# Shorter routing, half the scatters, earlier expert blocks and score heads in pairs, in a two-layer attention and FFN kernel

## The edit

Five things are changed together.

- Layer 0: for the four wide rows (`j < 4`) a unit is half the width of two heads instead of the whole width of one; only a unit that begins at column 0 is masked.
- Routing: the counts over earlier tiles and their total are summed by PE in PSUM (9 + 7 matmuls instead of 2 with the sums on VectorE), the running sum over experts is one scan instruction, the expert of each extra block is found on one partition each, and slot and weight are picked in one multiplication.
- Scatters: a token's row has two more columns, destination and weight, so that 32 scatters remain of 64, in four bursts of 8; VectorE rewrites these columns ahead of each burst.
- The first three steps of the expert blocks stand ahead of the last projection, on PE, ScalarE and VectorE.
- The last sum, `x_tok + mix1_b`, moves from GpSimd to VectorE.

```diff
 def units0(j):
-    size = 1 if j < 4 else 2 if j < 6 else 4
-    return [list(range(i, i + size)) for i in range(0, QUAD, size)]
+    w = (NT - j) * P
+    size = 2 if j < 6 else 4
+    cuts = [(0, w // 2), (w // 2, w)] if j < 4 else [(0, w)]
+    return [(list(range(i, i + size)), a, e) for i in range(0, QUAD, size) for a, e in cuts]
...
                 for h, j, a, e, at in score_spans(n):
                     rows = slice(64 * (h % 2), 64 * (h % 2) + STK)
-                    last = pe.matmul(psf[:, at + a:at + e], KT[rows, h // 2, j * P:(j + 1) * P],
+                    last = pe.matmul(psf[:, at:at + e - a], KT[rows, h // 2, j * P:(j + 1) * P],
                                      QT[rows, h // 2, j * P + a:j * P + e], start=True, stop=True)
...
-                pe.wait_ge(s0_mask, DONE0[R])
+                pe.wait_ge(s0_four, DONE0[R])
+                pe.wait_ge(s0_mask, MASKED0[R])
...
-                pe.matmul(o[:, 0:NT * NE], before[:], chosen, start=True, stop=True)
-                pe.matmul(o[:, NT * NE:2 * NT * NE], ones[:], chosen, start=True, stop=True).then_inc(rk_ps, 1)
+                pe.matmul(o[:, 0:NT * NE], before[:], chosen, start=True, stop=False)
+                for t in range(1, NT):
+                    pe.matmul(o[:, t * NE:NT * NE], ones[:], chosen[:, 0:(NT - t) * NE], start=False, stop=(t == NT - 1))
+                for t in range(NT):
+                    last = pe.matmul(o[:, NT * NE:(NT + 1) * NE], ones[:], r_m[:, t, :], start=(t == 0), stop=(t == NT - 1))
+                last.then_inc(rk_ps, 1)
...
-                    for t in range(1, NT):
-                        link(dve.tensor_tensor(r_a[:, t, :], r_a[:, t - 1, :], r_t[:, t - 1, :], ALU.add))
...
-                    for n, step in enumerate((1, 2, 4, 8, 16)):
-                        to = 2 + n % 2
-                        link(dve.tensor_copy(r_t[:, to, 0:step], r_t[:, at, 0:step]))
-                        link(dve.tensor_tensor(r_t[:, to, step:NE], r_t[:, at, step:NE], r_t[:, at, 0:NE - step], ALU.add))
+                    link(dve.tensor_tensor_scan(r_t[:, 2, :], r_t[:, 1, :], r_t[:, 1, :], 0.0, ALU.add, ALU.max))
...
-                    link(dve.tensor_tensor(over_at, iota[:, 0:NOVER].rearrange("p (b a) -> p b a", a=1).to_broadcast((P, NOVER, NE)),
-                                           r_t[:, 2:3, :].to_broadcast((P, NOVER, NE)), ALU.is_ge))
-                    link(dve.tensor_reduce(over_of[:], over_at, AX_X, ALU.add))
+                    link(dve.tensor_scalar(r_t[:, 3, :], r_t[:, 2, :], dist[:, 0:1], None, ALU.is_le))
+                    link(dve.tensor_reduce(over_of, r_t[:, 3, :], AX_X, ALU.add))
...
+                    k = part - 18 - 2 * TOPK
+                    if k >= 1:
+                        dve.wait_ge(x_sent, 16 * NT * k)
+                    link(dve.tensor_copy(slot_row[:, k, :], place_of[:, k, 0, :]))
+                    link(dve.tensor_scalar(xa[:, :, D].bitcast(U32), iota[:, k * NT:(k + 1) * NT], float(P), dist[:, 0:1],
+                                           ALU.mult, ALU.add))
+                    dve.tensor_copy(xa[:, :, D + 1], place_of[:, k, 1, :]).then_inc(slots_ready, 1)
...
-                    dve.tensor_tensor(mix1_b[:, r % 4, :], mix1_a[:, r % 4, :], s_tok[:, r, :], ALU.mult).then_inc(mixed, 1)
+                    link(dve.tensor_tensor(mix1_b[:, r % 4, :], mix1_a[:, r % 4, :], s_tok[:, r, :], ALU.mult))
+                    dve.tensor_tensor(x_tok[:, r, :], x_tok[:, r, :], mix1_b[:, r % 4, :], ALU.add).then_inc(x_ready, 1)
...
             for n in range(len(UNITS0)):
+                if UNITS0[n][2]:
+                    continue
                 diag = A0_unit(n)[:, :, 0:P]
...
-                if n == 0:
-                    pool.indirect_dma_start(out=xg_dram, out_offset=at, in_=xn_tok[:, t, :], in_offset=None).then_inc(x_sent, 16)
-                else:
-                    pool.indirect_dma_start(out=aux_dram, out_offset=at, in_=aux[:, k, t, :], in_offset=None)\
-                        .then_inc(aux_sent, 16)
+                pool.indirect_dma_start(out=xg_dram, out_offset=at, in_=xa[:, t, :], in_offset=None).then_inc(x_sent, 16)
...
-ROUTER = {"act": [6, 10, 16], "dve": [8, 12, 14] + [18 + i for i in range(10)] + [29] + [36 + 2 * i for i in range(9)]}
+ROUTER = {"act": [6, 10, 16], "dve": [8, 12, 14, 18, 20, 22, 24, 26, 27, 28, 29, 30, 31, 33] + [38 + 2 * i for i in range(4)]
+          + [46 + i for i in range(2 * TOPK)] + [55 + 12 * k for k in range(TOPK)]}
...
-SEND_AT = 56
-MOE_EARLY = 2
+SEND_AT = [57 + 12 * k + t for k in range(TOPK) for t in range(NT)]
+MOE_EARLY = 3
...
+        elif name == "moe":
+            if engine != "pool":
+                out.append(s)
```

More of the change, by code:

```diff
@@ L36, in units0 @@
 def units0(j):
-    size = 1 if j < 4 else 2 if j < 6 else 4
-    return [list(range(i, i + size)) for i in range(0, QUAD, size)]
-UNITS0 = [(R, heads) for R in range(ROWS0) for heads in units0(R % NT)]
-DONE0 = [sum(1 for r, _ in UNITS0 if r <= R) for R in range(ROWS0)]
+    w = (NT - j) * P
+    size = 2 if j < 6 else 4
+    cuts = [(0, w // 2), (w // 2, w)] if j < 4 else [(0, w)]
+    return [(list(range(i, i + size)), a, e) for i in range(0, QUAD, size) for a, e in cuts]
+UNITS0 = [(R, *unit) for R in range(ROWS0) for unit in units0(R % NT)]
+DONE0 = [sum(1 for u in UNITS0 if u[0] <= R) for R in range(ROWS0)]
+MASKED0 = [sum(1 for u in UNITS0 if u[0] <= R and u[2] == 0) for R in range(ROWS0)]
 MLP = 2048
@@ L64 @@
 EGROUPS = [(0, 5), (5, 9), (9, 14), (14, 19), (19, 26), (26, 33)]
+ROW = D + 2
 YRING = 6
@@ L115, in build_program @@
         x_tok = sb("x_tok", [P, NT, D])
-        xn_tok = sb("xn_tok", [P, NT, D])
+        xa = sb("xa", [P, NT, ROW])
+        xn_tok = xa[:, :, 0:D]
         xT_hi = sb("xT_hi", [P, NC, TOK], F32R)
@@ L126, in build_program @@
         consts = sb("consts", [P, 1])
-        blank = sb("blank", [P, D])
-        no_row = sb("no_row", [P, 2], U32)
-        aux = sb("aux", [P, TOPK, NT, 2], U32)
+        blank = sb("blank", [P, ROW])
         slot_row = sb("slot_row", [P, TOPK, NT], U32)
-        e_off = sb("e_off", [P, NOVER], I32)
-        aux_s = sb("aux_s", [P, NBLK, 2], U32)
+        e_off = sb("e_off", [P, 1], I32)
+        aux_s = sb("aux_s", [P, NBLK, 2])
         l0 = ExitStack()
@@ L198, in A0_unit @@
         def A0_unit(n):
-            R, heads = UNITS0[n]
-            return A0_row(R)[:, heads[0]:heads[-1] + 1, 0:(NT - R % NT) * P]
+            R, heads, a, e = UNITS0[n]
+            return A0_row(R)[:, heads[0]:heads[-1] + 1, a:e]
         l0a.close()
@@ L267, in build_program @@
         ones = sb("ones", [P, P])
-        lg, r_a, r_b, r_c, r_d, r_m, r_k, r_t, r_s = (scr[:, i, :].rearrange("p (t e) -> p t e", t=NT) for i in range(9))
-        over_at = scr[:, 0:4, :].rearrange("p i n -> p (i n)")[:, 0:NOVER * NE].rearrange("p (b e) -> p b e", b=NOVER)
+        lg, r_a, r_b, r_c, r_s, r_d, r_m, r_k, r_t = (scr[:, i, :].rearrange("p (t e) -> p t e", t=NT) for i in range(9))
+        picked = scr[:, 2:4, :].rearrange("p i (t e) -> p i t e", t=NT)
+        pick_of = scr[:, 4:6, :].rearrange("p i (t e) -> p i t e", t=NT)
         lgT = s_tok[0:NE, 0:4, :].rearrange("e t n -> e (t n)")
@@ L276, in build_program @@
         r_inv = sb("r_inv", [P, NT, 1])
-        slot_of, gate_of = (scr[:, 5, i * TOPK * NT:(i + 1) * TOPK * NT].rearrange("p (k t) -> p k t", k=TOPK)
-                            for i in range(2))
-        over_of = scr[:, 5, 2 * TOPK * NT:2 * TOPK * NT + NOVER]
+        place_of = scr[:, 6, 0:2 * TOPK * NT].rearrange("p (k i t) -> p k i t", k=TOPK, i=2)
+        over_of = scr[:, 6, 2 * TOPK * NT:2 * TOPK * NT + 1]
         l1a.close()
@@ L403, in load_rows @@
             def load_rows(b):
-                sp.dma_start(rows_of(b), xg_dram[b * P:(b + 1) * P, :]).then_inc(in_xg[b % NT], 16)
+                sp.dma_start(rows_of(b), xg_dram[b * P:(b + 1) * P, 0:D]).then_inc(in_xg[b % NT], 16)
             def load_wo(m):
@@ L419, in _ @@
             sp.wait_ge(pj_rot, 2 * len(PROJ))
-            sp.wait_ge(slots_ready, 1)
+            sp.wait_ge(slots_ready, TOPK)
             for g in range(2):
@@ L503, in score_spans @@
             def score_spans(n):
-                R, heads = UNITS0[n]
-                j = R % NT
+                R, heads, a, e = UNITS0[n]
                 for k, i in enumerate(heads):
-                    at = 1024 * (n % 2) + (0 if len(heads) == 1 else HALF * (k % 2) + 2 * P * (k // 2))
-                    for a, e in spans((NT - j) * P):
-                        yield R // NT * QUAD + i, j, a, e, at
+                    yield R // NT * QUAD + i, R % NT, a, e, 1024 * (n % 2) + HALF * (k % 2) + 2 * P * (k // 2)
             def scores0(n):
@@ L771, in gate_up1 @@
                         i = b + 1 - NE
[L772 removed]
+                        v = pe.value_load(e_off[i:i + 1, 0:1], min_val=0, max_val=(NE - 1) * 3 * D)
                         flat = ew[:].rearrange("p u m d -> p (u m d)")
```

(109 more changed lines are left out.)

25 lines of the change are left out of this document (8 added, 17 removed).

## The computation

```python
x = L0_attn_x
xn = _layernorm(x)
# 16 heads of 16, rope, layernorm of q and k; a = tril((q @ k.T) ** 4); a / sum(a) @ v
s = _L0_attn_ref(xn, w_qkv, w_out, ln_scale, ln_bias)
g = _silu(_L0_ffn_ref(xn, ...))      # packed 4-bit weights, MLP of 2048, gelu
x = x + s * g
xn = _layernorm(x)
# 16 heads of 128, 4 key heads, rope, alibi, 30 * tanh(scores / 30), causal softmax
s = _L1_attn_ref(xn, Wq, Wk, Wv, Wo, bo)
g = _silu(_L1_ffn_ref(xn, ...))
x = x + s * g

def _L1_ffn_ref(hidden, router_w, expert_bias, ...):     # 32 experts of 128, 4 per token, 1 shared
    scores = jnp.sqrt(jax.nn.softplus(flat @ router_w.T))
    _, idx = jax.lax.top_k(scores + expert_bias, K)
    topv = take_along_axis(scores, idx); topv = topv / (topv.sum() + 1e-20)
    probs = zeros((T, E)).at[arange(T)[:, None], idx].set(topv)
    out = sum over experts e of probs[:, e:e+1] * _clamped_swiglu(flat, e)
    return out + _clamped_swiglu(flat, shared)
```

## Baseline

| | |
|---|---|
| time, median of 3 | 938.86 us |
| the profiled execution's time | 934.1 us |
| its span in the trace | 932.3 us |
| PE busy | 818.2 us (88%) |
| DVE busy | 628.1 us (67%) |
| POOL busy | 523.3 us (56%) |
| ACT busy | 449.6 us (48%) |
| the chain that ended last | PE 60%, DVE 14%, POOL 12%, issue 5%, ACT 4%, DMA 3% |

### Its profile

The page is one execution under the profiler, slowest core; times in us unless marked ns, Lnnn a source line. Parts: engine busy times, 40 slices in busy tenths (PEclk is TensorE's granted clock), DMA queues, the critical chain, the costliest instruction groups (busy, mean ns, idle before and its releaser), DMA issues.

```text
span 932.3 us, 13718 instructions
## 1 busy us (share of the span) xinstructions
PE 818.2 (88%) x4679; PEld 646.3 (69%) x4679; DVE 628.1 (67%) x1126; ACT 449.6 (48%) x795; POOL 523.3 (56%) x578
## 2 busy tenths in 40 slices
PE   2999999888978858998897798979798999999995
PEld 2866666563323356787886697979798898887873
DVE  8387768279777656789889974647565654555563
ACT  3332221296666523676644454646555452555541
POOL 3466637148666426456445457887968652555543
PEclk9999999998777778999998998989999999999998
DMA  4210397000000012000000001111100277643215
GB/s 167 69 34 34 105 320 2 1 1 1 1 1 1 1 60 78 24 6 24 7 18 7 6 24 52 59 49 37 33 2 13 79 194 288 204 145 116 78 51 176
DMA packets 59219, 59.80 MB, mean 64 GB/s; under 512 B 22663, under 2 KB 50188, under 8 KB 59152
## 3 DMA queue, kind: packets, MB, share of 16 engines
q1 hardware_dynamic: 53568, 50.49, 19.1%
q0 software_dynamic: 5584, 8.45, 2.6%
HBM read 41.11 MB, written 21.86 MB: 68 GB/s over the span
## 4 chain that ended last, share of the span: by engine, by line
PE 60%; DVE 14%; POOL 12%; issue 5%; ACT 4%; DMA 3%; SPq 0%; POOLq 0%; DVEq 0%; ACTq 0%
PE ps L453 9%; PE ps L455 9%; PE ps L454 9%; PE ps L777 6%; PE ps L696 6%; PE ps L599 6%; PE ps L520 4%; PE ps L536 3%; PE ps L801 3%; DVE cap L1317 3%; DVE swap L1307 2%; POOL cT_lo L1634 2%; POOL xg_scratch L1654 2%; PE ps L758 1%; PE ps L492 1%
## 5 line engine op out<-in xcount | busy, mean ns | idle before, releaser
L994 ACT ACTIVATE cap<-cap 128x1024 f32<-128x1024 f32 (+7 forms) x128 | 86.9, 679 | 154.2 <-DVE cap L1317 154.0
L696 PE MATMUL ps<-V,P 128*128 128x129 f32 x1152 | 155.3, 282 | 0.0
L696 PEld LDWEIGHTS ps<-V,P 128*128 128x128 f32 x1152 | 148.4, 197 | 3.1
L1317 DVE SCALAR_TENSOR_TENSOR cap<-dist,ps 128x1024 f32<-128x1024 f32 (+7 forms) x128 | 95.8, 750 | 40.1 <-PE ps L455 25.5
L1532 POOL TENSOR_SCALAR_AFFINE_SELECT P<-P 128x128 f32<-128x128 f32 x128 | 39.0, 305 | 108.7 <-ACT P L999 108.5
L1663 POOL DMA_INDIRECT y_scratch<-y_sb,aux_s x63 | 62.0, 984 | 56.8 <-ACT y_sb L1038 29.7
L999 ACT ACTIVATE P<-cap 128x1024 f32<-128x1024 f32 (+7 forms) x128 | 87.6, 685 | 4.1
L453 PE MATMUL ps<-q_hi,k_hi 128*128 128x512 f32 x192 | 74.8, 390 | 5.9 <-DVE cap L1317 5.7
L1243 DVE TENSOR_TENSOR A<-A 128x1024 f32<-128x1024 f32 (+4 forms) x60 | 62.1, 1079 | 15.8 <-ACT A L943 15.7
L455 PE MATMUL ps<-q_lo,k_hi 128*128 128x512 f32 x192 | 69.5, 362 | 0.0
L777 PE MATMUL ps<-ew,xT 128*128 128x256 f32 (+1 forms) x252 | 67.1, 389 | 2.5 <-ACT xT L1024 1.3
(11 more groups left out here) (271 smaller groups left out, 2133.0 us busy)
## 6 DMA issues: line engine op xcount, KB each, us to landing
xg_scratch<-blank SPq DMA_DIRECT2D x1, 8064.0 KB, 32.5
xn_tok<-xg_scratch SPq DMA_DIRECT2D x63, 128.0 KB, 2.3
ew<-in_experts SPq DMA_DIRECT2D x3, 1920.0 KB, 8.7
ew<-in_experts SPq DMA_DIRECT2D x2, 2688.0 KB, 13.6
y<-y_scratch SPq DMA_DIRECT2D x8, 512.0 KB, 5.9
pk<-in_packed SPq DMA_DIRECT2D x8, 384.0 KB, 3.1
pks<-in_scales SPq DMA_DIRECT2D x8, 384.0 KB, 3.8
wqk<-in_wqk SPq DMA_DIRECT2D x20, 128.0 KB, 2.1
```

Source lines behind the costliest of these rows:

```text
L696: last = pe.matmul(ps[:, 4 + r % 2, o:o + D1 + 1], P1[:, h % 2, a:a + P], V1[:, j, h // REP, :], start=(j == 0), stop=(j == t))
L994: act.activation(cap[:, n % 2, 0:w], cap[:, n % 2, 0:w], ACT.Tanh, scale=1.0 / (CAP * float(D1) ** 0.5))\
L1317: dve.scalar_tensor_tensor(out=cap[:, n % 2, 0:w], in0=dist[:, 0:w], scalar=slope, in1=psf[:, 1024 * (n % 2):1024 * (n % 2) + w], op0=ALU. ...
```

## Measured

Run time went down by 3.7%.

The changed kernel takes 903.52 us (median of 4 runs, 901.0 to 904.86) where the kernel before took 938.7 us beside it: a ratio of 0.9628, 95% interval 0.9601 to 0.9654, 35 us less. The profiled executions differ by 33.1 us (spans of 932.3 and 899.2 us), and the two traces tell where these lie.

What follows compares the result with a forecast made beforehand. Layer 0's attention was taken as bound by TensorE and VectorE in turn; 938.86 us less 12 (pairs), 4 (scatters), 2 (routing) and 1 (first blocks) gave 920 us, range 909 to 932.

Steps and rivals of the forecast that it cites:

- Heads in pairs: Layer 0's attention: overlapping score matmuls of two heads save about 24 us, half counted as VectorE limits next: 12 us.
- 32 scatters fewer: Layer 1's heads: 32 of 64 scatter issues go, 31 us of POOL; about 5 us to be had, 4 us counted.
- The routing: Layer 1's routing: loses the 2.149 us comparison and some twenty short VectorE instructions, worth 2 us.
- The first blocks ahead of the last projection: Expert blocks' first steps, placed ahead of the last projection, fill TensorE waits: 1 us.
- The tail: End of the kernel: VectorE takes GpSimd's last sum and loses about what the saved hop gains; no gain counted.
- The way it could have been slower: Layer 0's attention at half clock, sums over values outgrow the pairs' gain, tail adds 2 us: 946 us; chance slower 0.07.

## Review

### Why the prediction was wrong

The kernel became faster, as forecast, but by 35 us where 19 were forecast (938.86 to 920), and 903.52 us lies under the range of 909 to 932. The gain, 33.1 us between the traces, is no single thing: 9.1 us are layer 0's attention, and 21.2 us lie where TensorE, or the end of the program, waited for GpSimd or VectorE (8.9 us in the heads with scatters, 7.4 in those with the routing, 4.85 in the tail). The forecast gave these 21.2 us only 6: it sized the first two by the wrong measure and didn't see the third. Put back alone, 32 small scatters cost their heads 9.5 us, the removed routing instructions 3.6 us, and a late end of GpSimd 6.2 us.

- **Heads in pairs, forecast 12 us: measured 9.1 in the traces, 7.7 given back when the one-head units were put back alone.** The step was right in kind: two heads' score matmuls overlap (0.50 us for 2 x 512 columns against 0.73 at the same clock). The Trainium skill says the same of the array in "TensorE: Matmul & The Clock Gate", Part 3: Packing small matmuls: matmuls that use only part of the array's rows can run in it concurrently, each in tiles of its own. Here the trace agrees, with these 0.50 and 0.73 us. The sum behind the 12 us did not hold, and that it came near is in part luck. The overlap was to free 24 us and VectorE to take half of it back. But the 24 us were priced at the half clock, where two units save 0.91 us; at full clock they save 0.46, and the mean granted clock of the stretch was 0.76. The score matmuls' busy time fell by 8.3 us (52.2 to 43.9). VectorE did take over as the limit: its squarings went from 3.9% of the chain of waits in the stretch to 37.5%. Fewer masks hold about 3 us of the gain at most: with a mask for every unit put back, the stretch was 110.9 us against 107.7 after and 116.8 before.

- **32 scatters fewer, forecast 4 us: 8.9 measured.** This step was mis-sized most visibly. It compared TensorE's idle share from 560 to 700 us, a tenth, with that from 700 to 756, a fifteenth, and counted the difference, about 5 us, as what could be had. The later stretch was taken as a measure of the idle time that would stay, but the scatters that the change removes ran from 658.5 to 752.7 us, and the 3.6 us of idle time in it were one wait for GpSimd, which went too. And idle time of TensorE was counted without asking what ended it. The answer was in the trace of before: in heads 7 to 14 all of its 18.2 us of idle time were four waits for one thing, the low halves of the contexts that GpSimd computes between its scatters. After the change they were 10.9 us. With 32 small scatters put back alone these heads took 200.45 us instead of 190.92 and the wait was 18.1 us again.

- **The routing, forecast 2 us: 7.4 measured.** Its instructions were called short and priced by a glance. VectorE was busy 118.45 of 136.23 us in heads 2 to 6, 19.0 of TensorE's 19.7 us of waits there were for VectorE, and it lost 10.5 us. With 21 of the removed instructions put back alone (6.4 us of VectorE) these heads took 3.6 us more. The spreading of the pieces was worth 0.5 us when it alone was undone. No run shows the other 3.3 us; the 4.1 us of VectorE's work that were not put back would give 2.3 of them at the same rate, an estimate.

- **The first blocks ahead of the last projection, forecast 1 us: 1.0 measured** from head 15 to the last scatter of results, with the loads of the rows in it. No run separates it, so the agreement shows nothing.

- **The tail, forecast 0 us: 4.85 measured.** The forecast let the sum that moves from GpSimd to VectorE lose there about what it gains by one hand-over less. This step failed by what it left out. From the last scatter until the last store had landed, the tail did come out 1.1 us longer. But before, the program ended 6 us after its last store had landed, since GpSimd's closing drain of 8.6 us began only at its last sum; moving the sum let the drain begin at the last scatter. With one wait that kept GpSimd to the end, and no work, the tail took 31.73 us instead of 25.54. The chain of waits of before ended on this very drain, and the forecast did not ask what the last 8 us of the span were.

- **The way it could have been slower**, a half clock through layer 0's attention, did not come: the mean granted clock of the stretch went from 0.76 to 0.79.

The rest, 1.8 us of the 33.1 between the two traces, lies where nothing was changed.

### What to carry to other kernels

Price a removed instruction by the wait that it ends, not by idle shares: list the bottleneck's waits in the stretch, and if one engine ends all of them, all of that idle time is the bound on what can be had, here 18.2 us of waits for an engine that was three quarters busy, of which 7.3 were got. Read a chain of waits to its very end, past the last data: here GpSimd's closing drain took 8 to 9 us, so it should begin early and lie behind other work. And when several changes come together, put each back alone and read its own stretch; the totals of short runs were too coarse for effects of 3 to 9 us.

### What the runs showed of the hardware

The closing drain of GpSimd took 8.6 us in the kernel before, 9.0 in the changed kernel and 7.8 to 9.0 in its six variants, while TensorE's took 1.6 us, VectorE's 0.46, ScalarE's 0.41 and SP's 7 ns. All these programs issue scatters from GpSimd until near their end; none without was run, so that the scatters make its drain long is not shown. The Trainium skill, in "VectorE: DVE Perf Modes", The DRAIN you can't avoid, gives the drains of a program's beginning and end as about 12 ns on all five engines; here the measurement decides, and GpSimd's was 650 to 750 times that.

VectorE's squarings of 1024 columns became 1335 ns long from 1276 when GpSimd masked every unit (GpSimd busy 94.9 us instead of 58.0), those of 640 columns 1019 ns from 883. So more work on GpSimd came with longer instructions on VectorE, in a stretch where VectorE was the limit. GpSimd's busy time alone doesn't set it: in the kernel before, with GpSimd busy 76.2 us on narrower masks, the same two took 1254 and 865 ns.
